# Query and key projections moved from the projection stage into the attention loop, one per head

**Profile.** The page is one execution under the profiler, slowest core; times in us unless marked ns, Lnnn a source line. Parts: engine busy times, 40 slices in busy tenths (PEclk is TensorE's granted clock), DMA queues, the critical chain, the costliest instruction groups (busy, mean ns, idle before and its releaser), DMA issues. The chain is left out here.

```text
span 1770.0 us, 24385 instructions
## 1 busy us (share of the span) xinstructions
PE 1706.3 (96%) x8366; PEld 1374.3 (78%) x8366; DVE 1043.6 (59%) x1795; ACT 736.7 (42%) x1528; POOL 253.5 (14%) x247
## 2 busy tenths in 40 slices
PE   6999999999999979979999899999999999999998
PEld 4777878778788868867777677777888888888887
DVE  4322455465424453449999799984565554655776
ACT  4421322232213332239999899982222222222221
POOL 4001200200300030100000000005144031033230
PEclk9999999999999989989999999999999999999999
DMA  7200210110100137833445245505010010011243
GB/s 290 91 13 0 66 42 29 43 48 13 48 7 24 48 111 259 289 152 87 121 138 139 82 132 161 142 27 177 1 48 24 1 48 24 1 48 54 90 131 132
DMA packets 75670, 149.61 MB, mean 85 GB/s; under 512 B 9497, under 2 KB 26521, under 8 KB 74018
## 3 DMA queue, kind: packets, MB, share of 16 engines
q1 hardware_dynamic: 75554, 148.17, 26.9%
HBM read 101.87 MB, written 46.27 MB: 84 GB/s over the span
## 5 line engine op out<-in xcount | busy, mean ns | idle before, releaser
L1509 DVE TENSOR_TENSOR pt_lo<-p_turn,pt_hi 128x512 fp32r<-128x512 f32 (+3 forms) x384 | 201.0, 550 | 25.4 <-ACT pt_hi L1484 17.8
L1502 DVE TENSOR_REDUCE row_top<-p_score 128x1 f32<-128x128 f32 (+7 forms) x256 | 189.5, 750 | 20.9 <-PE p_score L1436 20.6
L1476 ACT ACTIVATE prob<-p_score,row_top 128x128 f32<-128x128 f32 (+7 forms) x256 | 189.8, 744 | 7.9 <-DVE row_top L1502 5.8
L1484 ACT ACTIVATE pt_hi<-p_turn 128x512 fp32r<-128x512 f32 (+3 forms) x384 | 182.0, 493 | 12.7 <-issue 4.9
L1447 PE MATMUL p_turn<-ident,prob 128*128 128x128 f32 x1152 | 183.4, 278 | 3.7 <-DVE pt_lo L1509 3.4
L958 DVE TENSOR_TENSOR hid<-hid,p_up 128x512 f32<-128x512 f32 x64 | 44.0, 688 | 222.3 <-PE p_up L435 206.6
L1845 DVE TENSOR_TENSOR e_hid<-e_hid,e_p_up 128x512 f32<-128x512 f32 x64 | 44.0, 687 | 196.7 <-PE e_p_up L1731 196.7
L1462 PE MATMUL p_o<-pt_hi,v 128*128 128x512 f32 (+3 forms) x384 | 149.2, 396 | 3.9 <-ACT o_both L1492 3.1
L1447 PEld LDWEIGHTS p_turn<-ident,prob 128*128 128x128 f32 x1152 | 133.4, 143 | 17.6 <-DVE pt_lo L1509 4.3
L1434 PE MATMUL p_score<-stack 128*128 128x512 f32 (+3 forms) x384 | 129.8, 393 | 13.9 <-PEq L53 7.0
L705 ACT ACTIVATE hid<-p_gate 128x512 f32<-128x512 f32 x64 | 38.3, 598 | 223.1 <-PE p_gate L435 223.0
(11 more groups left out here) (259 smaller groups left out, 4004.0 us busy)
## 6 DMA issues: line engine op xcount, KB each, us to landing
stack<-qk_parked SPq DMA_DIRECT2D x256, 128.0 KB, 3.9
raw<-in_wgu SPq DMA_DIRECT2D x64, 256.0 KB, 2.8
qk_parked<-qk SPq DMA_DIRECT2D x16, 1024.0 KB, 3.9
v_parked<-v_out SPq DMA_DIRECT2D x16, 512.0 KB, 5.3
v<-v_parked SPq DMA_DIRECT2D x8, 1024.0 KB, 9.4
o_parked<-o_both SPq DMA_DIRECT2D x64, 128.0 KB
res<-in_x SPq DMA_DIRECT2D x8, 512.0 KB
rot<-in_w2t SPq DMA_DIRECT2D x4, 1024.0 KB, 7.4
```

The lines of the kernel that those rows point to most:

```text
L1476: act.activation(prob[r // QB][:, h % 2, r % QB, 0:width_of(r)], p_score[:, r % 2, 0:width_of(r)], ACT.Exp, bias=top[:, r:r + 1], accum_ou ...
L1484: act.activation(pt_hi[:, (BL * h + j) % PT, c0:W], p_turn[:, (BL * h + j) % TB, c0:W], ACT.Copy).then_inc(rounded, 1)
L1502: dve.tensor_reduce(top[:, r:r + 1], p_score[:, r % 2, 0:width_of(r)], AX_X, ALU.max, negate=True).then_inc(topped, 1)
L1509: dve.tensor_tensor(pt_lo[:, slot, c0:W], p_turn[:, (BL * h + j) % TB, c0:W], pt_hi[:, slot, c0:W].bitcast(F32), ALU.subtract).then_inc(sp ...
```

**Timings so far.**

| what | before |
| --- | --- |
| time, median of 3 (lowest to highest) | 1772.81 us (1772.62 to 1774.22) |
| the profiled execution: its time / its span | 1772.19 us / 1770.0 us |
| PE, DVE, ACT, POOL busy over the span | 96%, 59%, 42%, 14% |
| mean granted clock of PE | 0.986 |
| first job of `project_qkv` starts (PE) | 644.9 us |
| first matmul of `attention` starts | 784.8 us |

**Reference program.**

```python
qkv = x @ W_qkv.T + b_qkv
q, k, v = jnp.split(qkv, 3, axis=-1)          # each reshaped to (b, l, 16, 32)
scores = jnp.einsum('bqhe,bkhe->bhqk', q, k) * (1.0 / jnp.sqrt(32))
scores = jnp.where(causal, scores, -jnp.inf)
attn = jax.nn.softmax(scores, axis=-1)
out = jnp.einsum('bhqk,bkhe->bqhe', attn, v)
```

**Modification.**

`project_qkv` becomes `project_first`: it keeps the eight jobs of quad 0 and all value blocks, and its transfers of the first two stacks go ahead of the stores of the values. The 24 jobs of quads 1 to 3 go into `attention`, one to each of the 24 heads of quads 0 to 2. A job's four groups of three matmuls stand between other PE work; its PSUM bank is one of the three that the transposes use, taken as a thirteenth turn of each head. ACT reads it (`job_out`), POOL rounds and subtracts into a staging tile, and SP stores it once for two heads. POOL also splits the weights there. The probabilities are packed as a triangle in one tile to make room. SP's loop over quads is unrolled.

```diff
-def project_qkv(...)
+def project_first(..., bias, scale):
...
+            for n in range(4):
+                sp.wait_ge(qk_split, 2 * n + 2)
+                sp.dma_start(qk_dram[2 * (n % 2) + n // 2]..., qk[:, n % 2].bitcast(F32)).then_inc(qk_stored[n % 2], 16)
+            for i in range(2):
+                sp.wait_ge(qk_stored[i], 32)
+            for n in range(2):
+                load_stack(sp, stack, qk_dram, 0, n, first_loaded)
             for m in range(NT):
                 sp.wait_ge(v_split, m + 1)
...
-            with pe.Fori(1, QUADS) as it:
-                body(it, False)
...
 def attention(...)
...
-                   ("weigh", 5, 0), ("score", 6, 1), ("turn", 11, 0), ("weigh", 6, 0), ("turn", 0, 1),
-                   ("score", 7, 1), ("weigh", 7, 0), ("turn", 1, 1), ("turn", 2, 1), ("weigh", 8, 0),
-                   ("score", 0, 2), ("weigh", 9, 0)],
+                   ("weigh", 5, 0), ("score", 6, 1), ("turn", 11, 0), ("weigh", 6, 0), ("job", 0, 0),
+                   ("turn", 0, 1), ("job", 1, 0), ("score", 7, 1), ("job", 2, 0), ("weigh", 7, 0), ("job", 3, 0),
+                   ("turn", 1, 1), ("weigh", 8, 0), ("score", 0, 2), ("turn", 2, 1), ("weigh", 9, 0)],
...
                    ("exp", 5, 1), ("round", 10, 0), ("round", 11, 0), ("round", 0, 1), ("exp", 6, 1),
-                   ("round", 1, 1), ("exp", 7, 1)],
+                   ("job", 0, 0), ("round", 1, 1), ("exp", 7, 1)],
...
+        def slot_of(h, j):
+            return ((BL + 1) * h + j) % TB
...
+            def store_job(it, n):
+                sp.wait_ge(qk_split, 8 * it + 2 * n + 2)
+                sp.dma_start(qk_dram[4 * (it + 1) + 2 * (n % 2) + n // 2]..., staging[:].bitcast(F32)).then_inc(qk_stored, 16)
...
+        @block.gpsimd
+            def split_job(it, h):
+                n, part = divmod(h, 2)
+                pool.wait_ge(job_used, HB * it + h + 1)
+                if part == 0:
+                    wait(pool, qk_stored, 16 * (4 * it + n))
+                hi, lo = (staging[:, half, part * W:(part + 1) * W] for half in range(2))
+                pool.tensor_scalar(hi, val[:], 1.0, 0.0, ALU.mult, ALU.add).then_inc(qk_rounded, 1)
+                pool.wait_ge(qk_rounded, HB * it + h + 1)
+                pool.tensor_tensor(lo, val[:], hi.bitcast(F32), ALU.subtract).then_inc(qk_split, 1)
...
             def turn(it, h, j):
...
-                wait(pe, split, BL * (HB * it + h) + j - TB + 1)
+                past = j - TB + 1 if j >= TB else (-1 if h and j == 0 else 0)
+                wait(pe, split, BL * (HB * it + h) + past)
+                if h == 0 and j == 1 or h and j == 2:
+                    used = HB * it + h
+                    wait(pe, job_used, min(used, HB * (QUADS - 1)) if isinstance(it, int) else used)
...
+            def job(it, h, k):
+                i, t = divmod(h, 4)
+                if isinstance(it, int) and it == QUADS - 1:
+                    return
+                if k == 0:
+                    if t == 0:
+                        pe.wait_ge(w_split[i], it + 1)
+                    pe.wait_ge(split, BL * (HB * it + h) + BL - TB + 1)
+                acc = p_turn[:, slot_of(h, BL)]
+                pe.matmul(acc, w_hi[:, i, k], x_hi[:, t, k], start=(k == 0), stop=False)
+                pe.matmul(acc, w_hi[:, i, k], x_lo[:, t, k], start=False, stop=False)
+                mm = pe.matmul(acc, w_lo[:, i, k], x_hi[:, t, k], start=False, stop=(k == KD - 1))
+                if k == KD - 1:
+                    mm.then_inc(job_done, 1)
...
+            def job_out(it, h, _):
+                if isinstance(it, int) and it == QUADS - 1:
+                    return
+                act.wait_ge(job_done, HB * it + h + 1)
+                if h % 4 == 0:
+                    act.wait_ge(w_biased, 2 * it + h // 4 + 1)
+                wait(act, qk_split, HB * it + h)
+                act.activation(val[:], p_turn[:, slot_of(h, BL)], ACT.Identity, bias=pair_bias[:, h // 4:h // 4 + 1],
+                               scale=scale[:, 0:1]).then_inc(job_used, 1)
```

More of the change, by code:

```diff
@@ L1089, in load_values, with project_first @@
     sp.dma_start(v[:, b].rearrange("p t a h e -> p (t a h e)").bitcast(F32), v_dram[B * quad + b]).then_inc(loaded, 16)
-def project_qkv(nc, wqk, wv, qk_bias, qk_scale, masks, x_hi, x_lo, qk_dram, v_dram, stack, v_first, mask):
+def project_first(nc, wqk, wv, qk_bias, qk_scale, masks, x_hi, x_lo, qk_dram, v_dram, stack, v_first, mask, bias, scale):
     QUADS = HEADS // 4
@@ L1110, in project_qkv @@
         v_lo = sb("v_lo", [P, KD, D], F32R)
-        bias = sb("bias", [P, 2 * QUADS])
-        pair_bias = sb("pair_bias", [P, 2])
-        scale = sb("scale", [P, 1])
         one = sb("one", [P, 1])
@@ L1124, in project_qkv @@
         w_split = [sem(f"w_split{i}") for i in range(2)]
-        w_biased = [sem(f"w_biased{i}") for i in range(2)]
         job_done, job_used = sem("job_done"), sem("job_used")
@@ L1136, in _, with load_w @@
         def _(sp):
[L1137 to L1154, removed]
+            def load_w(i):
+                sp.dma_start(raw_w[:, i], wqk[0, i]).then_inc(w_loaded[i], 16)
+            load_w(0)
+            sp.dma_start(bias[:, 0:2 * QUADS], qk_bias).then_inc(consts, 16)
             sp.dma_start(scale[:], qk_scale).then_inc(consts, 16)
-            load_w(0, 1, True)
+            load_w(1)
             for k in range(KD):
                 sp.dma_start(raw_v[:, k], wv[:, k]).then_inc(wv_loaded, 16)
-            body(0, False)
+            for n in range(4):
+                sp.wait_ge(qk_split, 2 * n + 2)
+                sp.dma_start(qk_dram[2 * (n % 2) + n // 2].rearrange("h p n -> p h n"), qk[:, n % 2].bitcast(F32))\
+                    .then_inc(qk_stored[n % 2], 16)
+            sp.dma_start(mask_f[:], masks).then_inc(mask_loaded, 16)
+            for i in range(2):
+                sp.wait_ge(qk_stored[i], 32)
+            for n in range(2):
+                load_stack(sp, stack, qk_dram, 0, n, first_loaded)
             for m in range(NT):
@@ L1165, in _, with split_w @@
                     .then_inc(v_stored[m % BANKS], 16)
[L1166 to L1171, removed]
+                if m == 11:
+                    for i in range(BANKS):
+                        sp.wait_ge(v_stored[i], 32)
+                    load_values(sp, v_first, v_dram, 0, 0, first_loaded)
             for i in range(BANKS):
                 sp.wait_ge(v_stored[i], 16 * NT // BANKS)
-            for b in range(B):
-                load_values(sp, v_first, v_dram, 0, b, first_loaded)
-            with sp.Fori(1, QUADS - 1) as it:
-                body(it, False)
[L1178 to L1181, removed]
+            sp.wait_ge(first_loaded, 2 * STACKS + 16)
         @block.gpsimd
         def _(pool):
[L1185 to L1189, removed]
+            def split_w(i):
+                pool.wait_ge(w_loaded[i], 16)
                 pool.tensor_tensor(w_hi[:, i].rearrange("p k m -> p (k m)"), raw_w[:, i].rearrange("p k m -> p (k m)"),
                                    one[:, :].to_broadcast([P, D]), ALU.mult).then_inc(w_rounded[i], 1)
-                pool.wait_ge(w_rounded[i], quad + 1)
+                pool.wait_ge(w_rounded[i], 1)
                 pool.tensor_tensor(w_lo[:, i], raw_w[:, i], w_hi[:, i].bitcast(F32), ALU.subtract).then_inc(w_split[i], 1)
@@ L1197, in _ @@
             for i in range(2):
-                split_w(0, i, True)
+                split_w(i)
             for k in range(KD):
@@ L1203, in _ @@
                 pool.tensor_tensor(v_lo[:, k], raw_v[:, k], v_hi[:, k].bitcast(F32), ALU.subtract).then_inc(wv_split, 1)
-            with pool.Fori(1, QUADS) as quad:
-                for i in range(2):
-                    split_w(quad, i)
         @block.tensor
         def _(pe):
[L1210 to L1224, removed]
+            for m in range(QK):
+                i, t = divmod(m, 4)
+                if t == 0:
+                    pe.wait_ge(w_split[i], 1)
+                if m >= BANKS:
+                    pe.wait_ge(job_used, m + 1 - BANKS)
+                for k in range(KD):
+                    for y, (w, x) in enumerate(((w_hi, x_hi), (w_hi, x_lo), (w_lo, x_hi))):
+                        mm = pe.matmul(p_job[:, m % BANKS], w[:, i, k], x[:, t, k], start=(k + y == 0),
+                                       stop=(k == KD - 1 and y == 2))
+                mm.then_inc(job_done, 1)
             pe.wait_ge(wv_split, KD)
@@ L1233, in _ @@
                 mm.then_inc(v_done, 1)
-            with pe.Fori(1, QUADS) as it:
-                body(it, False)
         @block.scalar
         def _(act):
[L1239 to L1248, removed]
-            act.wait_ge(consts, 32)
-            body(0, True)
+            act.wait_ge(consts, 32)
+            act.wait_ge(scale_done, 1)
+            for m in range(QK):
+                i = m // 4
+                act.wait_ge(job_done, m + 1)
+                if m >= 2:
+                    act.wait_ge(qk_split, m - 1)
```

(132 more changed lines are left out.)

**After the run.** Slower: a run takes 2.1% more time than it did.

| what | before | after |
| --- | --- | --- |
| time, median (lowest to highest) | 1773.51 us (1772.62 to 1775.61) | 1810.55 us (1808.65 to 1812.16) |
| ratio, 95% interval | | 1.0207 (1.0189 to 1.0224) |
| profiled execution: time / span | 1772.19 / 1770.0 us | 1810.87 / 1809.0 us |
| mean granted clock of PE | 0.986 | 0.986 |
| projection's first load to attention's first score | 639.7 to 784.8 = 145.1 us | 643.5 to 733.8 = 90.3 us |

The change makes the kernel 37 us slower. The projection stage is 54.8 us shorter and the attention 90.6 us longer; the stage began 3.8 us later in this one execution, and the sum is, within 1 us, the 39 us between the two spans.

What follows compares the result with a forecast made beforehand. Before, PE bounds the projection of quads 1 to 3 and ACT the attention; after, PE, close to ACT, bounds heads with a job. 1772.8 - 60 saved + 38 added = 1751 us, range 1734 to 1777 us.

Steps and rivals of the forecast that it cites:

- the shortened stage saves about 60 us: Projection stage: 64 us behind the values removed, less some 4 us given back by the stores, leaves about 60 us saved.
- 4 us lost to the later value stores: End of the projection stage: the values' stores, now behind the first stacks, give back some 4 us of the saving.
- rounding on POOL and the transfers by way of DRAM end no wait: Attention: POOL's rounding and the stores have a head's time for each job and should end no wait.
- 13.7 us would be a head's time: Attention, 24 heads with a job: each takes 13.7 us, 1.6 more than before, 38 us in all.
- a wait of the next head's third transpose for the job's bank: Attention, PE: the next head's third transpose waits for the bank the job holds; no separate size given.
- the engines' sums: Attention, head with a job: PE needs 13.1 us and ACT 12.6 us, so PE becomes the bound, close to ACT.
- The way to the other side: Attention: two banks left for transposes, PE's 2.7 and ACT's 0.8 us unhidden, 3.5 a head, 84 in all, ending at 1797 us.

**Why the prediction was wrong.**

The main cause of the 37 us: the attention's engines run fixed lists in order, and the change put its work where ACT, the engine that set the pace, must wait. Of the 32 heads 24 got a moved job, twelve matmuls into one PSUM bank and ACT's read of it. Such a head grew from 12.1 to 15.6 us; over five of them in a row the profile lists waits of ACT of 2.8 us a head, nearly all for the next head's first transposes and for the job's last matmuls. Part of the price is not the moved work at all. The job takes a turn in the rotation of the three transpose banks, which makes it thirteen steps a head instead of twelve, and that alone, with no job moved, took the old kernel from 1774.94 to 1809.02 us.

The account, from kernels that differ in one part each: the changed kernel without the jobs' matmuls and reads, and with twelve steps as before, measured 1718.35 us against 1775.43, a saving of 57 us. The thirteenth step alone added 34 us to the old kernel. The changed kernel with three quarters of the job's matmuls left out measured 1774.48 us, level with the old kernel's 1774.94; what these three leave, 57 - 34 - 0.5 = 22.5 us, is put down to ACT's 24 reads and the first three of each job's matmuls. The other nine matmuls cost 1810.55 - 1774.48 = 36 us. So the 22.5 us are a remainder, and they take the step's price in the old kernel to be its price in the changed one. The head times speak for that: 12.1 us before, 13.3 with the step (in the old kernel, and in the changed kernel's heads without a job), 14.0 with the read and the first three matmuls, 15.6 with the other nine matmuls.

Point by point:

- That the shortened stage saves about 60 us, after 4 us lost to the later value stores, was close: 57 us between the medians, 54.8 us from the stage's first load to the attention's first score. With the value stores put back ahead the kernel took 1807.62 us, so that loss is 3 us at most.
- That rounding on POOL and the transfers by way of DRAM end no wait was right: with all of that in place and the jobs out, a head took 12.1 to 12.4 us.
- That 13.7 us would be a head's time, 1.6 us more in each of 24 heads, is the step that failed. Heads with a job took 15.6 to 15.9 us, and the eight without one 13.3 instead of 12.1.
- Its first fault was a missing term. The prediction named a wait of the next head's third transpose for the job's bank; such waits came to 3.6 us in all 24 heads. It overlooked that one more step shifts every bank. The next head's first transpose now needs the bank of block 10 instead of block 9, so it waits until DVE has taken the remainder of block 10 (what the rounding left), behind a row maximum of 1.08 us; and this in all heads, also those without a job. ACT stands about 1.2 us there.
- Its second fault was to price the job by the engines' sums: PE 13.1 us, ACT 12.6 us, and some 0.6 us for waits between them. In the measured head ACT waited 1.63 us for the job's last three matmuls, while the widest exponential, which stands behind the read in its list, had its maximum 0.7 us before the read began. With the same instructions in another order a head took 14.4 to 15.0 us and the kernel 1785.98 us. That is 25 us less and still above before; so order was part of it, and 13.7 us was too low even then. Whether the rest is PE's added volume or could be ordered away is not shown.
- The way to the other side that the prediction named, the job's 2.7 us on PE and 0.8 us on ACT adding up unhidden to 3.5 us a head and 1797 us, had the size of a head right by luck and the parts wrong. Of these 3.5 us about 1.2 belong to the thirteenth step, 0.7 to the read with the first three matmuls, and 1.6 to the other nine matmuls. It missed the total by 13.5 us, as it left the eight heads without a job at 12.1 us and the stage's saving at 60.

Two remedies were not tried. One is to let DVE make the remainder of block 10 ahead of the row maximum. The other is a fourth bank for the transposes: the stage's tiles are two for scores of four kilobytes a partition, three for transposes and one for the products of two kilobytes each, 16 kilobytes in all. The Trainium skill, in "PSUM — Partial Sum Buffer", section Specifications (TRN2), gives eight banks of 2 KiB a partition; by that they are all taken, and no run here shows it.

**What to carry to other kernels.**

Before work is put into slack, ask which entry of the pacing engine's list will stand behind it: idle time spread over a head hides a lump of work only if its users come late enough in every list. A ring of buffers is part of the schedule: here three banks divided the twelve steps of a head; one more step shifts every reuse by one, so redo the distances from freeing to reuse at the seam, also for rounds where the new step stays empty. Time that one part alone in the old kernel, and all the others without it: here that split a loss of 36 to 37 us into 57 saved and some 93 paid.

**What the runs showed of the hardware.**

PE's busy share was no guide. It fell from 98% to 96% of the steady attention while ACT's fell from 98% to 80% and a head grew by 29%. A matmul of 512 columns is recorded with about 390 ns where the next one starts after 0.23 us, so the records overlap, and each can cover a wait of up to 0.16 us. At that pace PE's work (14,848 columns and 36 transposes a head, eight of them in 0.79 us; 6,144 columns more with the job) fills by estimate 84% of a head before and 83% after. The Trainium skill, in "Perfetto Trace Analysis", section Tensor Engine Instruction (MATMUL, LD_WEIGHTS), states that the end of a matmul in the profile is computed from the size of the instruction and not observed. This trace agrees by those two numbers, 390 ns recorded and 0.23 us from start to start. ACT's gaps, with their releasers, told where the time went.

Element-wise work on POOL beside DVE slowed DVE's attention instructions, which read PSUM, by nothing that shows: DVE's remainders took 550 ns on average before and 551 after, its maxima 750 and 750.
